# Retention layer with FFN on eight cores: sums of squares in bf16, and the FFN weight loads in one piece each

## The chip, the cores and the metric

One Trainium2 chip, eight cores. Each core runs the same program on its own share of the input and nothing is exchanged between them. The metric is the device time of the slowest core in microseconds (us); less is better.

## What is computed

The input x has the shape (2, 8192, 1024); d_model is 1024, there are 16 heads of 64, and the FFN is 4096 wide.

```python
xn = layernorm(x)
Q, K, V = (xn @ Wq + bq), (xn @ Wk + bk), (xn @ Wv + bv)      # 16 heads of 64
mask = where(i >= j, 0.99 ** (i - j), 0)
retained = ((Q @ K.T / 8) * mask) @ V                          # no softmax
normed = (retained - mean) * rsqrt(var + 1e-5) * gamma + beta  # over the 1024
s = (normed * sigmoid(xn @ Wg + bg)) @ Wo + bo
g = silu(gelu(xn @ w1 + b1) @ w2 + b2)
out = x + s * g
```

## The kernel before

**Shares and stages.** A core has 2048 positions of one sequence (four cores to a sequence) and the 3072 positions ahead of them, which it needs only for the state that enters its share. Stage 0 reads these 3072 positions (xpre), normalises them and builds the state [64 x 64 per head] from them, through the sums M and T. Stage 1 is the retention over the 2048 positions in eight groups of 256 (GRP), and leaves s in HBM (s_scr). Stage 2 is the FFN over the same eight groups, and writes the output.

**Stage 1.** For each group g of 0 to 7 the program is: stageM2(g), then stageE_pre(g+2), stageS(g), stageM1(g+1), stageE_fin(g+2), stageL(g) (lines 999 to 1028). stageM1 makes V and K by position (lines 526 and 543, 512 columns per matmul, one PSUM buffer pPJ), and Q and K transposed (line 564, 256 columns). stageM2 makes the gate (line 601 with WgS, then a sigmoid on ScalarE), the masked scores and the retained values by pairs of heads, kept as f32 in rsbS, and the next state. stageE loads x (line 484), makes the layer norm's statistics on VectorE (stageE_pre) and the normalised, transposed xn (stageE_fin). stageS makes mean and variance over the 1024 channels, which lie across partitions: line 706 sums rsbS and line 723 its squares, each with a column of ones as weights, eight matmuls accumulating into one row of pLATE. Both are f32. The squares come from ScalarE (line 720) and go to four f32 buffers in the space of AsS, so that square 4 overwrites square 0. Line 712 reads the first sum on VectorE, and a chain of small VectorE steps (lines 728 to 762) makes the reciprocal root. stageL normalises and multiplies by the gate (VectorE and GpSimd, lines 779 to 792), multiplies by Wo (line 799), copies to sstgS (line 810) and stores to s_scr (line 813, from GpSimd's DMA queue).

**Order and waits.** Every operation goes to one engine's program in the order in which it is added, and names tokens that it reads and writes. The program waits for the last writer of a token that is read, and for the last writer and all readers of one that is written; a DMA has landed when its semaphore says so. A DMA waits on the engine that issues it, in that engine's order. Each issuing engine has eight DMA semaphores in rotation, so its DMA number k also waits for number k - 8 to have landed.

**Weights.** Two big SBUF tensors, WB1 and WB2 (32768 bf16 columns each), hold Wk, Wv, Wq, Wg and Wo and the working buffers in stage 1, and w1 and w2 in stage 2. GpSimd's DMA queue casts w1 and w2 once from f32 to bf16 in HBM (w1b, w2b: lines 978 and 980), behind the loads of Wg and Wo. w1 is loaded into WB1 by SyncE: columns 0 to 24575 after stageM1(7) (line 1008, tokens w.k, w.v, w.q) and the other 8192 when Wg is free (line 1015, token w.g). w2 is loaded into WB2 by ScalarE in three pieces: a quarter between stageS(7) and stageL(7) (line 1019), a half after stageL(7) (line 1045), which waits among others for b.sstg, so for the last store of s_scr, and a quarter over Wo (line 1048). The last two share the token w.2b, so that the second waits for the first. w2S maps a column of w2 to its place.

**Stage 2.** Per group and half of the 4096: line 1073 multiplies xn by w1 (four quarters of 32 matmuls each, PSUM buffers pH0 and pH1 in turn), GELU on ScalarE (line 1084) frees each buffer and makes hT; then line 1098 multiplies hT by w2 into pY0 and pY1. After both halves: tanh, the products with s and the sum with x, and the store. Line 1073 reads the tokens w.1a or w.1b, line 1098 w.2a or w.2b.

**Start.** SyncE issues 16 small constants and tables (line 353), the ninth of them cpre, then the loads of xpre (line 829); the first of those is SyncE's DMA number 16 and waits for number 8, cpre.

## Time and profile before

| | us |
|---|---|
| runs shown | 1738.88 and 1819.37, median 1779.13 |
| the profiled execution | 1756.93 |
| its span, slowest core (core 2) | 1755.2 |
| spans of the eight cores | 1725.9 to 1755.2 |
| TensorE busy on core 2 | 1351.7 (77%) |
| VectorE, ScalarE, GpSimd busy | 469.5, 285.5, 146.4 |

The rows further down are of core 2 in that one execution. Times in the views by time count from the span's start. PE is TensorE, PEld its weight loads, DVE VectorE, ACT ScalarE, POOL GpSimd, SP SyncE; a q behind a name is that engine's sequencer, where DMAs are issued and waited for. A number in brackets is the idle time of the engine just before the row, with what ended it. PEclk is the granted share of the full TensorE clock of 2.4 GHz. Matmul ends are modelled, so of a run of matmuls the distance from start to start is the surer number.

### The profile page before, as it was taken

What the parts mean: (1) busy time and instruction counts of PE and PEld (TensorE: products, weight loads), DVE (VectorE), ACT (ScalarE), POOL (GpSimd) and SP (SyncE); (2) the same over time, 40 slices, a digit from 0 to 9 for tenths busy, and PEclk for the clock granted to TensorE, in tenths of its full rate; (3) what the DMA queues carried; (4) which work ended last, traced back from release to release, by engine and by line L of the source; (5) the groups of instructions that cost most, each with busy time, mean ns of one, the idle gap of its engine ahead of it and who ended that gap; (6) DMA issues with size and microseconds to landing.
All of it is one profiled execution on the core that took longest, in us unless ns stands there. A gap on an engine that the chain in (4) does not pass through costs nothing.

```text
span 1755.2 us, 21208 instructions; the slowest of 8 cores (1725.9 to 1755.2 us)
## 1 busy us (share of the span) xinstructions
PE 1351.7 (77%) x7527; PEld 714.7 (41%) x7594; DVE 469.5 (27%) x1196; ACT 285.5 (16%) x594; POOL 146.4 (8%) x144
## 2 busy tenths in 40 slices
PE   0499966886287776886877868866599999999993
PEld 0144323523134323333343234432266666666662
DVE  0774001344044234233442342334001110111011
ACT  0021210110010110202101102011122222222221
POOL 0000000001000101001001010010002211221122
PEclk9988776877569677697686777976699999999997
DMA  7331034999700000001000000062402101210120
GB/s 155 103 115 46 1 72 80 125 114 119 115 1 24 25 1 25 25 0 48 1 24 25 1 1 25 1 220 80 168 1 72 49 31 66 73 51 34 61 73 36
DMA packets 16333, 100.43 MB, mean 57 GB/s; under 512 B 3301, under 2 KB 3686, under 8 KB 11878
## 3 DMA queue, kind: packets, MB, share of 16 engines
q0 software_dynamic: 6144, 44.06, 14.4%
q1 hardware_dynamic: 9654, 46.62, 8.2%
q10 hardware_dynamic: 432, 8.39, 1.3%
q8 instruction: 63, 1.03, 0.2%
q14 instruction: 40, 0.33, 0.1%
HBM read 109.56 MB, written 33.55 MB: 82 GB/s over the span
## 4 chain that ended last, share of the span: by engine, by line
PE 69%; DVE 12%; DMA 7%; issue 6%; ACT 3%; POOL 2%; DVEq 1%; SPq 0%; ACTq 0%; POOLq 0%
PE pY L1098 12%; PE pH L1073 10%; PE pPJ L564 7%; PE pM L876 6%; PE pPJ L526 4%; PE pS L799 4%; PE pPJ L543 3%; PE pPJ L601 3%; DMA s_scr<-WB 3%; PE pRT L651 2%; PE pRT L665 2%; PE pLATE L723 2%; PE pM L904 2%; DVE WB L636 2%; POOL xg L1136 1%
## 5 line engine op out<-in xcount | busy, mean ns | idle before, releaser
L1073 PE MATMUL pH<-xnT,WB 128*128 128x256 bf16 x2048 | 230.0, 274 | 26.2 <-ACT hT L1084 25.3
L1073 PEld LDWEIGHTS pH<-xnT,WB 128*128 128x128 bf16 x2048 | 200.4, 98 | 57.2 <-issue 31.4
L1098 PE MATMUL pY<-WB,hT 128*128 128x512 bf16 x992 | 219.3, 379 | 1.7
L799 PE MATMUL pS<-WB 128*128 128x512 bf16 x248 | 102.1, 539 | 124.2 <-POOL WB L789 70.9
L1098 PEld LDWEIGHTS pY<-WB,hT 128*128 128x128 bf16 x1024 | 100.2, 98 | 117.4
L1130 DVE SCALAR_TENSOR_TENSOR xg<-pY,xg 128x1024 f32<-128x1024 f32 x16 | 19.6, 1225 | 468.7 <-ACT xg L1127 426.7
L1084 ACT ACTIVATE hT<-pH,b1Ts 128x256 bf16<-128x256 f32 x256 | 99.3, 480 | 209.6 <-PE pH L1073 209.6
L564 PE MATMUL pPJ<-xnT,WB 128*128 128x256 bf16 x1024 | 117.9, 276 | 12.3 <-DVE WB L555 12.3
L564 PEld LDWEIGHTS pPJ<-xnT,WB 128*128 128x128 bf16 x1024 | 93.7, 98 | 38.3 <-issue 16.3
L799 PEld LDWEIGHTS pS<-WB 128*128 128x128 bf16 x256 | 28.1, 116 | 191.6 <-issue 184.6
L876 PE MATMUL pM<-WB 128*128 128x512 bf16 x378 | 102.9, 435 | 0.5
L636 DVE TENSOR_TENSOR WB<-pSCB,maskS 128x256 bf16<-128x256 f32 x64 | 27.2, 425 | 247.8 <-PE pSCA L630 245.2
L789 POOL TENSOR_TENSOR WB<-WB 128x256 bf16<-128x256 f32 x32 | 23.1, 723 | 729.9 <-DVE WB L785 729.9
L526 PE MATMUL pPJ<-WB,xnT 128*128 128x512 bf16 x240 | 69.1, 446 | 14.7 <-DVE WB L555 12.3
L543 PE MATMUL pPJ<-WB,xnT 128*128 128x512 bf16 x256 | 59.5, 387 | 20.3 <-ACT WB L538 20.3
L1136 POOL TENSOR_TENSOR xg<-sld,xg 128x1024 f32<-128x1024 f32 x16 | 37.4, 2337 | 406.4 <-DVE xg L1133 354.9
L845 PE MATMUL pMR<-WB,cpreB 128*1 128x512 bf16 x48 | 16.8, 493 | 68.8 <-DVE WB L469 68.8
L876 PEld LDWEIGHTS pM<-WB 128*128 128x128 bf16 x384 | 41.6, 109 | 59.3 <-issue 56.4
L810 ACT COPY WB<-pS 128x512 f32<-128x512 f32 x32 | 18.7, 585 | 260.3 <-PE pS L805 215.1
L601 PE MATMUL pPJ<-xnT,WB 128*128 128x256 bf16 x512 | 58.6, 274 | 0.9 <-issue 0.8
L555 DVE TENSOR_SCALAR WB<-pPJ,kusS 128x1024 bf16<-128x1024 f32 x16 | 20.5, 1284 | 125.1 <-PE pPJ L550 125.1
L672 ACT COPY WB<-pRT 128x256 f32<-128x256 f32 x64 | 23.8, 372 | 180.0 <-PE pRT L665 180.0
(135 smaller groups left out, 1388.9 us busy)
## 6 DMA issues: line engine op xcount, KB each, us to landing
xg<-xpre SPq DMA_DIRECT2D x12, 1024.0 KB, 6.1
xg<-xseg SPq DMA_DIRECT2D x8, 1024.0 KB, 5.8
w1b<-w POOLq DMA_DIRECT2D x1, 8192.0 KB, 105.3
w2b<-w POOLq DMA_DIRECT2D x1, 8192.0 KB, 180.5
s_scr<-WB POOLq DMA_DIRECT2D x16, 512.0 KB, 2.9
xg<-xseg SPq DMA_DIRECT2D x16, 512.0 KB, 4.7
sld<-s_scr SPq DMA_DIRECT2D x16, 512.0 KB, 3.4
out<-sld POOLq DMA_DIRECT2D x16, 512.0 KB, 3.0
```

The source lines that it names most:

```text
L526: A("tensor", lambda e, it=it, dm=dm, ns=ns, gc=gc: e.matmul(pPJ[:, 512 * ns:512 * ns + 512], xnT[:, 2048 * dm + gc + 128 * it:2048 * dm + ...
L543: A("tensor", lambda e, it=it, dm=dm, ns=ns, gc=gc: e.matmul(pPJ[:, 512 * ns:512 * ns + 512], xnT[:, 2048 * dm + gc + 128 * it:2048 * dm + ...
L564: A("tensor", lambda e, wsl=wsl, dt=dt, dm=dm, half=half, gc=gc: e.matmul(pPJ[:, half:half + GRP], wsl(1024 * dm + 128 * dt, 128), xnT[:, ...
L601: A("tensor", lambda e, wsl=wsl, dt=dt, dm=dm, half=half, gc=gc: e.matmul(pPJ[:, half:half + GRP], wsl(1024 * dm + 128 * dt, 128), xnT[:, ...
L636: A("vector", lambda e, hh=hh, jb0ap=jb0ap: e.tensor_tensor(Pm[hh][:, 0:256], jb0ap, maskS[:, 0:256], ALU.mult), reads=[jb0t, "c.mask"], w ...
L651: A("tensor", lambda e, h=h, ro=ro, hh=hh: e.matmul(pRT[ro:ro + 64, 0:256] if ro == 0 else pRT[64:128, 0:256], VS[:, 64 * h:64 * h + 64], ...
L799: A("tensor", lambda e, it=it, dt=dt, ns=ns: e.matmul(pS[:, :], AsS[:, GRP * dt + 128 * it:GRP * dt + 128 * it + 128], WoS(1024 * dt + 512 ...
L876: A("tensor", lambda e, jt=jt, at=at, ns=ns, pM=pM, o=o: e.matmul(pM[:, 512 * ns:512 * ns + 512], XH(1024 * jt + 128 * at, 128), XH(1024 * ...
L1073: A("tensor", lambda e, dht=dht, dm=dm, sub=sub, pH=pH, gc=gc: e.matmul(pH[:, 256 * sub:256 * sub + 256], w1S(4096 * dm + 128 * dht, 128), ...
L1084: A("scalar", lambda e, dht=dht, lt=lt, sub=sub, pH=pH: e.activation(hT[:, 256 * lt:256 * lt + 256], pH[:, 256 * sub:256 * sub + 256], AF. ...
L1098: A("tensor", lambda e, lt=lt, dht=dht, ns=ns, it=it, pY=pY, half=half: e.matmul(pY[:, 512 * ns:512 * ns + 512], hT[:, 256 * lt + 128 * it ...
L1136: A("gpsimd", lambda e, sb=sb: e.tensor_tensor(scrB[:, :], sb[:, :], scrA[:, :], ALU.mult), reads=[stok, "b.scrA"], writes=["b.scrB"])
```

## The change

Three edits. The squares of stageS become bf16 with eight buffers of their own, in AsS, and are summed with a bf16 column of ones (ocbS), which is one constant more to load. The two loads of w1 become one, and the three of w2 one; both stand after stageL(7) in the program. Each weight has one token, w.1 and w.2, and w2 lies in WB2 in its own order.

```diff
+        ocbS = SB("ocbS", [128, 1], BF16)
...
-        def w2S(c0, n):
-            b, off = divmod(c0, 1024)
...
+        w2S = lambda c0, n: WB2[:, c0:c0 + n]
...
             ("c.ident", identS, ident_d), ("c.ocf", ocfS, ocf_d),
+            ("c.ocb", ocbS, ocb_d),
...
-                AsF = AsS.bitcast(F32)
                 for dt in range(NDM):
-                    j = dt % 4
-                    sqap = AsF[:, 256 * j:256 * j + 256]
-                    sqtok = ["b.As.%d" % (2 * j), "b.As.%d" % (2 * j + 1)]
+                    sqap = AsS[:, 256 * dt:256 * dt + 256]
                     A("scalar", lambda e, dt=dt, sqap=sqap: e.activation(
                         sqap, rsbS[:, GRP * dt:GRP * dt + GRP], AF.Square),
-                      reads=["b.rsb.%d" % dt], writes=sqtok)
+                      reads=["b.rsb.%d" % dt], writes=["b.As.%d" % dt])
                     A("tensor", lambda e, dt=dt, sqap=sqap: e.matmul(
-                        pLATE[0:1, 256:512], ocfS[:, :], sqap,
+                        pLATE[0:1, 256:512], ocbS[:, :], sqap,
...
-                if g == 6:
-                    A("sync", lambda e: e.dma_start(
-                        out=w1S(0, 24576), in_=w1b.ap()[:, 0:24576]),
...
-                if g == 7:
-                    A("sync", lambda e: e.dma_start(
-                        out=w1S(24576, 8192), in_=w1b.ap()[:, 24576:32768]),
-                      reads=["w.1hbm"], writes=["w.1b", "w.g", "b.T"],
-                      dma=True)
-                    A("scalar", lambda e: e.dma_start(
-                        out=WB2[:, 8192:16384], in_=w2b.ap()[:, 0:8192]),
...
-        A("scalar", lambda e: e.dma_start(
-            out=WB2[:, 16384:32768], in_=w2b.ap()[:, 8192:24576]),
-          reads=["w.2hbm"], writes=list(w2tl), dma=True)
-        A("scalar", lambda e: e.dma_start(
-            out=WB2[:, 0:8192], in_=w2b.ap()[:, 24576:32768]),
-          reads=["w.2hbm"], writes=["w.2b", "w.o"], dma=True)
+        A("sync", lambda e: e.dma_start(out=w1S(0, 32768), in_=w1b.ap()),
+          reads=["w.1hbm"],
+          writes=["w.1", "w.k", "w.v", "w.q", "w.g"]
+                 + ["b.M.%d" % at_ for at_ in range(NDM)] + ["b.T"], dma=True)
+        A("scalar", lambda e: e.dma_start(out=w2S(0, 32768), in_=w2b.ap()),
+          reads=["w.2hbm"],
+          writes=("w.2", "w.o", "r.mst", "r.mrow", "r.zB", "r.bvs")
+                 + tuple("xnh.%d" % j_ for j_ in range(NPT)) + WB2_A_TOKENS,
+          dma=True)
...
-                                  reads=["w.1a" if dm < 6 else "w.1b", "xnT"],
+                                  reads=["w.1", "xnT"], writes=[htok])
...
-                                         "w.2a" if dht < 8 else "w.2b"],
+                                  reads=["b.hT.%d" % lt, "w.2"], writes=[ytok])
```

WB2_A_TOKENS names b.sstg, b.Qs, b.Ks, b.V and b.Ku, among others.

## Rows read from the trace of the kernel before

**Rows 1.** Cores: span and mean granted TensorE clock, the slowest core.

```profile
core 2: 1755.2 us, clock 0.824
```

**Rows 2.** Page, the chain that ended last: shares of the span by line.

```profile
PE pY L1098 12%; PE pH L1073 10%; PE pPJ L564 7%; PE pM L876 6%; PE pPJ L526 4%; PE pS L799 4%; PE pPJ L543 3%; PE pPJ L601 3%; DMA s_scr<-WB 3%; PE pRT L651 2%; PE pRT L665 2%; PE pLATE L723 2%; PE pM L904 2%; DVE WB L636 2%; POOL xg L1136
```

**Rows 3.** Chain by time, end of group 0: start us, us, what.

```profile
440.12 33.37 DMA s_scr<-WB
```

**Rows 4.** Timeline of GpSimd: start us, us, engine, line, operation [idle before].

```profile
291.78 0.57 POOL L980 DMA_DIRECT2D w2b<-w  x1
```

**Rows 5.** DMA issues: queue, count, KB each, median us to landing.

```profile
w2b<-w POOLq DMA_DIRECT2D x1, 8192.0 KB, 180.5
...
WB<-w1b SPq DMA_DIRECT2D x1, 6144.0 KB, 22.0
WB<-w2b ACTq DMA_DIRECT2D x2, 2048.0 KB, 8.2
WB<-w2b ACTq DMA_DIRECT2D x1, 4096.0 KB, 14.5
```

**Rows 6.** Windows of line 723: stretch, PE busy, PEld busy, PEclk, DMA share, GB/s.

```profile
519.80:523.50 3.70, 3.61 (x16) 1.28 (x16) 1.00 0.01 2
634.80:640.30 5.50, 5.30 (x16) 1.64 (x16) 0.69 0.00 0
751.40:756.70 5.30, 5.14 (x16) 1.58 (x16) 0.70 0.00 0
...
1207.00:1211.00 4.00, 3.61 (x16) 1.28 (x16) 1.00 0.01 4
```

**Rows 7.** Chain by time, stageM1 behind stageS of group 2.

```profile
640.36 3.40 PE pPJ L526 x15
...
664.00 14.34 PE pPJ L564 x128
```

**Rows 8.** Timeline around line 723 of group 2, and line 799 of group 7.

```profile
626.52 1.33 ACT L720 ACTIVATE WB<-WB 128x256 f32<-128x256 f32 x4
...
634.90 5.30 PE L723 MATMUL pLATE<-WB,ocfS 128*1 128x256 f32 x16 [4.00 <-DVE WB L712]
...
638.53 1.17 PEld L723 LDWEIGHTS pLATE<-WB,ocfS 128*1 128x1 f32 x6 [0.30 <-issue]
...
1233.65 3.57 PE L799 MATMUL pS<-WB 128*128 128x512 bf16 x8 [0.82 <-ACT WB L810]
```

**Rows 9.** Line 1015 by itself: duration ns, first and last start us.

```profile
L1015 SPq DMA_DIRECT2D WB<-w1b x1: 327/327/327, 1175.3 to 1175.3; - x1
```

**Rows 10.** Timeline of the seam between stage 1 and stage 2.

```profile
1246.53 7.15 PE L1073 MATMUL pH<-xnT,WB 128*128 128x256 bf16 x64 [0.82 <-ACT WB L810]
1246.98 0.53 POOL L813 DMA_DIRECT2D s_scr<-WB  x1 [7.36 <-ACT WB L810]
1250.24 0.33 ACTq L1045 DMA_DIRECT2D WB<-w2b  x1
1264.79 0.33 ACTq L1048 DMA_DIRECT2D WB<-w2b  x1
1265.26 1.28 ACT L1084 ACT_TABLE_LOAD   x1 [18.88 <-DMA WB<-w2b]
1266.56 3.02 ACT L1084 ACTIVATE hT<-pH,b1Ts 128x256 bf16<-128x256 f32 x8
...
1268.27 9.64 PE L1073 MATMUL pH<-xnT,WB 128*128 128x256 bf16 x64 [14.59 <-ACT hT L1084]
...
1277.96 13.76 PE L1098 MATMUL pY<-WB,hT 128*128 128x512 bf16 x62
```

**Rows 11.** Chain by time, the start.

```profile
4.45 18.44 DMA cpreS<-cpre
22.94 16.61 DMA xg<-xpre
```

**Rows 12.** Timeline of SyncE at the start, one constant.

```profile
1.46 0.43 SPq L353 DMA_DIRECT2D ocfS<-ocfc  x1
```

More of the change, by code:

```diff
@@ L330, in build_nc @@
         w1S = lambda c0, n: WB1[:, c0:c0 + n]
-        def w2S(c0, n):
-            b, off = divmod(c0, 1024)
-            if b < 8:
-                pb = 8192 + 1024 * b
-            elif b < 24:
-                pb = 16384 + 1024 * (b - 8)
-            else:
-                pb = 1024 * (b - 24)
-            return WB2[:, pb + off:pb + off + n]
+        w2S = lambda c0, n: WB2[:, c0:c0 + n]
         for nm, dst, src in [
             ("c.ident", identS, ident_d), ("c.ocf", ocfS, ocf_d),
+            ("c.ocb", ocbS, ocb_d),
             ("c.orb", orbS, orb_d),
@@ L1006, in build_nc @@
                     stageM1(g + 1)
-                if g == 6:
-                    A("sync", lambda e: e.dma_start(
-                        out=w1S(0, 24576), in_=w1b.ap()[:, 0:24576]),
-                      reads=["w.1hbm"],
-                      writes=["w.1a", "w.k", "w.v", "w.q"]
-                             + ["b.M.%d" % at_ for at_ in range(NDM)],
-                      dma=True)
-                if g == 7:
-                    A("sync", lambda e: e.dma_start(
-                        out=w1S(24576, 8192), in_=w1b.ap()[:, 24576:32768]),
-                      reads=["w.1hbm"], writes=["w.1b", "w.g", "b.T"],
-                      dma=True)
-                    A("scalar", lambda e: e.dma_start(
-                        out=WB2[:, 8192:16384], in_=w2b.ap()[:, 0:8192]),
-                      reads=["w.2hbm"],
-                      writes=["w.2a", "b.Qs", "b.Ks", "b.V", "b.Ku",
-                              "r.zB", "r.bvs"]
-                             + ["xnh.%d" % j_ for j_ in range(8)],
-                      dma=True)
                 if g + 2 < NG:
@@ L1037, in build_nc @@
                       "p.LATE", "p.S"])
-        w2tl = (["w.2b", "w.o", "r.mst", "r.mrow", "b.sstg", "b.sqsb",
-                 "b.vR", "b.yR", "b.nmrR", "b.tA0", "b.tA1", "b.tB0",
-                 "b.tB1", "b.Pm00", "b.Pm01", "b.Pm10", "b.Pm11"]
-                + ["b.As.%d" % i_ for i_ in range(NDM)]
-                + ["b.Gt.%d" % i_ for i_ in range(NDM)]
-                + ["b.rsb.%d" % i_ for i_ in range(NDM)]
-                + ["xnh.%d" % j_ for j_ in range(8, NPT)])
-        A("scalar", lambda e: e.dma_start(
-            out=WB2[:, 16384:32768], in_=w2b.ap()[:, 8192:24576]),
-          reads=["w.2hbm"], writes=list(w2tl), dma=True)
-        A("scalar", lambda e: e.dma_start(
-            out=WB2[:, 0:8192], in_=w2b.ap()[:, 24576:32768]),
-          reads=["w.2hbm"], writes=["w.2b", "w.o"], dma=True)
+        A("sync", lambda e: e.dma_start(out=w1S(0, 32768), in_=w1b.ap()),
[7 more added lines that the diff above has]
+          dma=True)
         _p3 = ExitStack()
@@ L1078, in build_nc @@
                                     stop=(dm == NDM - 1), skip_group_check=True),
-                                  reads=["w.1a" if dm < 6 else "w.1b", "xnT"],
-                                  writes=[htok])
+                                  reads=["w.1", "xnT"], writes=[htok])
                         for sub in range(4):
```

4 lines of the change are left out of this document (1 added, 3 removed).

## Prediction

> **What bounds the kernel now.** I read the cores first: core 2 is the slowest, at 1755.2 us with a mean granted clock of 0.824 [rows 1]. All cores do the same work on other data, so one core's trace can be argued from. Then the chain of waits: TensorE (PE) lines lead it, and the change's line 723 is among them with 2% of the span, some 37 us over eight groups [rows 2]. PE executes in program order, and within a group of 256 positions its order is stageM2, stageS, stageM1 of the next group, the transposes, stageL. So whatever PE spends in line 723 pushes the next group, unless something later waits for a fixed point in time. There is one such point: in group 0 the chain sits 33.37 us in the first store of s_scr, which waits behind the cast of w2 on GpSimd's DMA queue [rows 3]. That cast was issued at 291.78 [rows 4] and takes 180.5 us to land [rows 5], so it lands at 472.3, whatever group 0 does. Third I read the seam between attention and FFN, where the loads of w1 and w2 lie, and fourth the start; their rows come below with parts B and C.
>
> **Part A, the sums of squares in bf16.** Line 723 has eight matmuls per group, and each shows as two records of 256 columns, 16 in all. In a group at full clock the 16 take 3.61 us, 0.226 us for one: the stretches at 519.80 and 1207.00, granted clock 1.00 [rows 6]. The clock there is at its upper level, 2.4 GHz; in the other stretches shown the mean is 0.69 to 0.70, a mix of that level and 1.2 GHz, and the 16 take 5.14 to 5.30 us. Of groups 1 to 7, three are of the first kind and four of the second (four of the seven are shown, the first and the last among them). Group 0 is left out: its gain is swallowed by the cast, which lands no earlier [rows 3 to 5].
>
> After the change each product is one bf16 matmul of 256 columns. The nearest row is line 564, the same length in bf16 at full clock: 128 in 14.34 us, 0.112 us each [rows 7]. Eight take 0.90 us, so a group at full clock gains 3.61 - 0.90 = 2.7 us. At 1.2 GHz the nearest row is line 799, 512 columns: 8 in 3.57 us, 0.446 each [rows 8]; half of it, 0.22 for 256 columns, is an estimate from that row, and eight take 1.8 us. In such a group the clock rises while line 723 is still running: PE had worked without a gap from 634.90, and the last six weight loads follow closely from 638.53 on, so it rose about 3.7 us after the line began [rows 8]. I let it rise at the same moment after the change. Then 3.7 - 1.8 = 1.9 us of slow clock fall on the value projection (line 526) that follows, which now runs at the upper level throughout, 15 matmuls in 3.40 us [rows 7]. That costs half of 1.9, 0.95 us. Gain: 5.2 - 1.8 - 0.95 = 2.5 us. Sum: 3 x 2.7 + 4 x 2.5 = 18.1 us.
>
> Bounds of A. If the projection stays fast, the four gain 5.2 - 1.8 = 3.4 each, 21.7 in all. If the whole first pass of line 526 (16 x 0.227 = 3.6 us) turned slow, it would lose 3.6, the four gain nothing (5.2 - 1.8 - 3.6), and 7.5 is left. I take 18.1, because in the row the clock rises inside an unbroken stretch, and line 526 keeps it unbroken.
>
> What does not change: PE waits 4.00 us before line 723 for the VectorE read of line 712, which comes late because stageE_pre's statistics stand ahead of it [rows 8]. This stays, and it also covers the squares: ScalarE makes four in 1.33 us [rows 8], the eight bf16 buffers need no second round, and all eight are made in under 3 us. The stall of the second four squares on PE goes, but it was ScalarE's and off the path.
>
> **Part B, the loads of w1 and w2.** The load of w1 looks as if it moved behind stageL(7), but SyncE waits by tokens, not by place: the latest is w.g, whose last reader is the gate projection (line 601) of group 7. The second half of w1 has that same wait today and is issued at 1175.3 [rows 9]. Nothing else that SyncE issues stands between; its next loads, x and s of FFN group 0, are issued behind both halves today too, and are used only at the end of that group. So one load of 8192 KB starts at about 1175. At the rate of the 6144 KB load, 22.0 us [rows 5], it takes 29.3 us and lands at 1205, 41 us before line 1073 starts at 1246.53 [rows 10]. Cost nothing; its cover is the rest of group 7, and beyond that each microsecond costs one.
>
> w2 is different. Today a quarter comes early, and after stageL(7) ScalarE issues 4096 KB at 1250.24 (when the last s_scr store, issued at 1246.98, has landed) and 2048 KB at 1264.79. The second shares the token w.2b with the first, so ScalarE stands still until the first has landed; the GELUs are queued behind it. The table load starts at 1265.26, the first GELU at 1266.56, and PE, which had filled both pH buffers by 1246.53 + 7.15 = 1253.7, waits 14.59 us and resumes at 1268.27 [rows 10]. Its next 64 matmuls take 9.64 instead of 7.15 us, 2.5 us lost to the clock after the idle time; line 1098 starts at 1277.96.
>
> After the change there is one issue at 1250.24, behind the same s_scr store, and ScalarE is free at 1250.6: table load 1.28 us, eight GELUs 3.02 us [rows 10]. The first four are done by 1253.5, so PE runs on, and the first half's line 1073 is finished at 1253.7 + 7.15 = 1260.9. Then line 1098 waits for all of w2. 8192 KB at the rate of the 6144 KB load: 22.0 x 8192/6144 = 29.3 us, landing at 1279.5. So line 1098 starts 1.6 us later than today, after 18.6 us of idle, and I charge it the same 2.5 us for the clock, now paid there instead of in line 1073. B = +4.1 us. The stall is thus not removed: it moves from ScalarE's GELU to PE's wait for w2.
>
> Bounds of B: the loads took 8.2, 14.5 and 22.0 us for 2048, 4096 and 6144 KB [rows 5]. The smallest step gives 22.0 + 6.3 = 28.3, four times the smallest load 32.8. With the clock loss between nothing and twice 2.5: +0.6 to +10.
>
> A rule of the Trainium skill speaks against this part: the page "DMA: Bandwidth & Descriptors", section "Rules for kernel authors", wants a DMA issued early and waited for late, and the change issues a quarter of w2 later. By that rule alone the quarter's time would be lost; the trace agrees only in part, since most of the 18.88 us that ScalarE stood still ahead of its table load [rows 10] came from having two late loads, one behind the other. The same page's "Specifications" give about 358 GB/s for HBM per core; by it w2 would take some 23.4 us (an estimate) and the sum would be some 6 us lower, but the 6144 KB load ran at 286 GB/s.
>
> **Part C, one more constant.** It stands ahead of cpre, for whose landing the first load of xpre waits: cpre is issued at 4.45 and takes 18.44 us, then xpre takes 16.61, and all that follows starts there [rows 11]. One issue of such a table is 0.43 us [rows 12]. Its packets lie ahead in the queue: 18.44 us for the ninth table is at most 2.0 for one. I take 1.0, bounds 0 (the transfers may be waiting for GpSimd's traffic anyway) and 2.0.
>
> **Sum.** The profiled execution took 1756.93 us around its span of 1755.2. 1756.93 - 18.1 + 4.1 + 1.0 = 1743.9, 0.7% less. The median of the runs shown, 1779.13, is the mean of 1738.88 and 1819.37; the sum starts from the profiled time, which lies 18 us above the lower. Own range: 1756.9 - 21.7 + 0.6 = 1736 to 1756.9 - 7.5 + 10 + 2 = 1761.
>
> **Rivals.**
> (1) The clock eats part A: the fp32 products were what brought the clock up, and line 526 pays in the four mixed groups. 7.5 instead of 18.1: 1754.5. For it: a granted clock of 0.69 in line 723 [rows 6] and the upper level right after it. Against: the projection is just as unbroken. 0.17.
> (2) w2 comes faster. By the smallest step from the smallest load, 8.2 + 3 x 6.3 = 27.1 us, B is +1.9 and the time 1741.7; hidden altogether (landing by 1260.9) it would be 1756.9 - 18.1 - 17.1 + 1.0 = 1722.7. Against: 4096 and 6144 KB ran at the same rate. 0.10.
> (3) Slower: w1 is not free until stageL(7) ends, and both loads start near 1247. 16384 KB through the same engines take 58.6 us, so both have landed near 1307; line 1073 starts about there, line 1098 14.3 us later, at 1321, 43 us after today's. 1756.9 - 18.1 + 43 + 1 = 1783. It begins to cost where w1 lands after 1246.5, and the whole turns slower than before from 13 us beyond. Against: the issue at 1175.3 with the same token. 0.06.
> (4) Part A's gain is waited away, as in group 0: 1756.9 + 4.1 + 1.0 = 1762. Against: the DMA share in the stretches of line 723 after group 0 is 0.01 and less [rows 6]. 0.05.
> The forecast itself: 0.62.
>
> **How the numbers follow.** The likeliest gives 1744. All cases named lie within 2% of the profiled time (1721.8 to 1792), about what a measurement of this kernel can tell from no change; the signs are mostly faster, the size is small. Outside lie only a w2 that is hidden with part A at its upper bound, case (3) with a slower transfer, and the scatter of runs: 0.08 faster, 0.85 same, 0.07 slower. The range starts at the own range's 1736 less the 18 us between the profiled execution and the lower run, 1718, and ends near case (3), because the two runs shown lie 80 us apart: 1718 to 1780.
>
> **What would show it.** Line 723 with 64 records instead of 128, under 2 us per group and its granted clock 0.5 in the groups that are mixed now; line 526 below 1.00 just behind it. One issue of w1 at the end of line 601 of group 7, landed before line 1073. One issue of w2, GELUs at once after it, PE idle some 18 us ahead of line 1098 rather than 14.6 in line 1073. Group 1's start unmoved, behind the cast. Wrong would make it: w1 landing after line 1073 could start, w2 taking over 33 us, or a slow clock through the whole projection.

## The result, and the profile after

The changed kernel takes 1726.13 us, the median of its runs (1721.85 to 1867.25); beside them the kernel before takes 1749.24. The ratio of the times is 0.9885, with a 95% interval of 0.9845 to 0.9926; it leaves out the runs above 1800 us, two of each kernel (in the changed kernel, all cores of one die had a granted clock of 0.74 to 0.81 in them). So the change gains 1.15%, within the 2% that a measurement of this kernel tells from no change. The forecast of no clear change holds; its ratio, 1743.9/1756.93 = 0.9926, is the upper end of the interval. By the ratio the gain is some 20 us (13 to 27), where 13 were forecast. Compared like with like it is 13 to 16 us, and the next paragraphs say why.

The profiled execution of after took 1743.87 us, 13.1 us less than the profiled execution of before. It lies 18 us above the median because cores 2 and 3 begin the value projection of group 0 some 20 us later than the other six cores (at 287 to 291 us, the others at 265 to 270). The profile of before shows the same two cores in the same position. The cause is their clock in the start: in both profiles cores 2 and 3 have a granted clock of 0.81 from 84 to 198 us and again from 205 to some 244 us, where the other six cores go between 1.00 and 0.50. Windows of that stretch in after, core 2 and then core 0: busy time (instructions) of PE, PEld, DVE, ACT and POOL, then granted clock, DMA share and GB/s:

```profile
84.00:198.00 114.00, 111.03 (x419) 45.26 (x425) 58.25 (x178) 23.97 (x27) 0.00 (x0) 0.81 0.19 65
84.00:198.00 114.00, 107.13 (x479) 46.07 (x478) 58.74 (x181) 28.12 (x35) 0.00 (x0) 0.97 0.19 65
```

In the 14 traces of this study the cores that start late are exactly those with such a stretch: one pair of neighbours (2 and 3, or 6 and 7) in seven traces, both pairs in one, none in six. Below, such a pair is called a late pair. What decides it, no run shows; it comes and goes with one and the same kernel (after has it, e11 does not).

The timed runs fall apart in the same way. Below 1800 us five runs of before lie at 1738.88 to 1742.52 and three at 1755.95 to 1757.88; the median, 1749.24, lies in the gap between them. Of after eight lie at 1721.85 to 1729.41 and one at 1736.66, and in that one cores 6 and 7 have a mean clock of 0.828, the others 0.835 to 0.845. (That before's three have a late pair is inferred from their times.) Without a late pair the medians are 1739.95 and 1725.75, 14.2 us apart; in e11, on another chip, it is 16.1 us; the two profiles, both with cores 2 and 3 late, are 13.1 us apart. The ratios below are to all such runs of before, with and without a late pair in differing shares, so differences of some tenths of a per cent between two of them say little. Means over the eight cores are given beside core 2 wherever a size matters.

The page of after, its span and its chain that ended last [rows 2]. The sums of squares (line 713 now) are no longer among the lines named:

```profile
span 1742.1 us, 21166 instructions; the slowest of 8 cores (1708.4 to 1742.1 us)
...
PE pY L1064 13%; PE pH L1040 9%; PE pPJ L557 7%; PE pM L866 6%; PE pPJ L519 4%; DMA s_scr<-WB 4%; PE pPJ L594 3%; PE pPJ L536 3%; PE pS L789 3%; PE pRT L644 2%; PE pRT L658 2%; PE pM L894 2%; DMA cpreS<-cpre 2%; DMA WB<-w2b 2%; DVE WB L629 2%
```

The core that the rows of before showed [rows 1]:

```profile
core 2: 1739.7 us, clock 0.829
```

Windows of line 713 on core 2 of after: stretch, its sum and PE busy, PEld busy, granted clock, DMA share, GB/s. They answer to [rows 6]:

```profile
519.60:521.50 1.90, 1.86 (x8) 0.88 (x8) 0.50 0.00 0
632.10:634.00 1.90, 1.86 (x8) 0.88 (x8) 0.50 0.00 0
744.10:745.90 1.80, 1.69 (x8) 0.78 (x8) 0.61 0.00 0
...
1191.60:1193.00 1.40, 1.15 (x8) 0.63 (x8) 1.00 0.01 3
```

There are eight records where there were sixteen, 1.15 to 1.86 us where there were 3.61 to 5.30. A clock of 0.50 is the lower level, 1.2 GHz, throughout. The groups did not keep their kind: the stretch at 519, at 1.00 in before, is at 0.50 in after.

Windows of the first pass of the value projection (line 519), right behind line 713 of group 2 and the same pass of a later group:

```profile
634.00:639.00 5.00, 3.87 (x15) 1.59 (x16) 0.87 0.00 0
1089.00:1094.00 5.00, 3.40 (x15) 1.49 (x16) 1.00 0.00 0
```

In group 2 the pass pays for part of the gain: 3.87 us for the 15 matmuls that took 3.40 before [rows 7], at 0.87 instead of the upper level.

The chain of waits of core 2 of after: start us, us, what. The first two answer to [rows 11], the third to [rows 3]:

```profile
4.91 28.88 DMA cpreS<-cpre
33.85 6.61 DMA xg<-xpre
...
438.93 34.37 DMA s_scr<-WB
```

cpre takes 10.4 us longer to land, xpre 10.0 us less, so the start ends where it did. Group 0's store lands at 473.30 (473.49 in before): group 0 still ends with the cast of w2.

The seam on core 2 of after, a timeline in the form of [rows 10], and below it the load of w1 by itself and the DMA issues with their time to landing, in the form of [rows 9] and [rows 5]:

```profile
1228.30 16.22 PE L1040 MATMUL pH<-xnT,WB 128*128 128x256 bf16 x128 [0.93 <-ACT WB L800]
1228.65 0.53 POOL L803 DMA_DIRECT2D s_scr<-WB  x1 [7.38 <-ACT WB L800]
1232.84 0.34 ACTq L1013 DMA_DIRECT2D WB<-w2b  x1
1234.12 1.28 ACT L1050 ACT_TABLE_LOAD   x1 [6.07 <-PE pH L1040]
1235.42 1.57 ACT L1050 ACTIVATE hT<-pH,b1Ts 128x256 bf16<-128x256 f32 x4
...
1260.11 15.36 PE L1064 MATMUL pY<-WB,hT 128*128 128x512 bf16 x62 [15.58 <-DMA WB<-w2b]
1275.30 14.14 PE L1040 MATMUL pH<-xnT,WB 128*128 128x256 bf16 x128
```

```profile
L1009 SPq DMA_DIRECT2D WB<-w1b x1: 327/327/327, 1160.7 to 1160.7; - x1
```

```profile
WB<-w1b SPq DMA_DIRECT2D x1, 26.4
WB<-w2b ACTq DMA_DIRECT2D x1, 26.8
```

w1 is issued once and lands at 1187, 41 us before its first matmul. The GELUs follow the single issue of w2 at once, and PE waits 15.58 us ahead of line 1064: one wait in the place of another.

**Where the time went.** Both profiles were cut at the same places on PE, start to start, and averaged over the eight cores (us):

| stretch | before | after | difference | forecast |
|---|---|---|---|---|
| start to the value projection of group 0 | 273.5 | 273.0 | -0.5 | +1.0 |
| from there to the gate projection of group 1 | 187.3 | 186.5 | -0.8 | 0 |
| gate projection of group 1 to that of group 7 (six groups) | 691.7 | 674.2 | -17.5 | -15.4 |
| gate projection of group 7 to the first line H (1073, now 1040) | 78.3 | 75.1 | -3.2 | -2.7 |
| first line H to first line Y (1098, now 1064) | 30.1 | 31.6 | +1.5 | +1.6 |
| first line Y to the end | 477.6 | 479.5 | +1.9 | +2.5 |
| whole span | 1738.5 | 1720.0 | -18.5 | -13.0 |

The forecast's -18.1 for part A is split here by groups: two at full clock (2.7) and four mixed (2.5) in the six, one at full clock in group 7. On core 2 alone the six groups give -15.0 and group 7 -3.1, together -18.1. The mean core gains 18.5 us and the time less, because the time is that of the slowest core and the cores are further apart: the six groups take 688.5 to 694.7 us by core in before and 670.5 to 682.6 in after. The 682.6 are those of core 3, which gains only 9.5 us there and is the slowest in after, where core 2 was in before.

### The profile page after: what moved, and what is told of

The parts are those of the page before. It is cut to its first block, busy times and chain, and to the rows that moved or that the text cites. A ratio compares the mean times of both kernels' runs of the same rounds, so it can differ in the third digit from the quotient of the medians.

```text
span 1742.1 us, 21166 instructions; the slowest of 8 cores (1708.4 to 1742.1 us)
## 1 busy us (share of the span) xinstructions
PE 1341.3 (77%) x7530; PEld 710.9 (41%) x7530; DVE 469.4 (27%) x1196; ACT 282.7 (16%) x594; POOL 147.0 (8%) x144
## 3 DMA queue, kind: packets, MB, share of 16 engines
q0 software_dynamic: 6144, 44.06, 14.4%
## 4 chain that ended last, share of the span: by engine, by line
PE 67%; DVE 12%; DMA 8%; issue 6%; ACT 3%; POOL 2%; DVEq 1%; SPq 0%; ACTq 0%; POOLq 0%
PE pY L1064 13%; PE pH L1040 9%; PE pPJ L557 7%; PE pM L866 6%; PE pPJ L519 4%; DMA s_scr<-WB 4%; PE pPJ L594 3%; PE pPJ L536 3%; PE pS L789 3%; PE pRT L644 2%; PE pRT L658 2%; PE pM L894 2%; DMA cpreS<-cpre 2%; DMA WB<-w2b 2%; DVE WB L629 2%
## 5 line engine op out<-in xcount | busy, mean ns | idle before, releaser
L1064 PE MATMUL pY<-WB,hT 128*128 128x512 bf16 x1024 | 225.0, 381 | 17.9 <-DMA WB<-w2b 17.9
L1040 PEld LDWEIGHTS pH<-xnT,WB 128*128 128x128 bf16 x2048 | 199.2, 98 | 42.6 <-issue 18.1
L789 PE MATMUL pS<-WB 128*128 128x512 bf16 x256 | 107.7, 544 | 123.8 <-POOL WB L779 66.2
L557 PE MATMUL pPJ<-xnT,WB 128*128 128x256 bf16 x1024 | 119.5, 279 | 12.3 <-DVE WB L548 12.3
L557 PEld LDWEIGHTS pPJ<-xnT,WB 128*128 128x128 bf16 x1024 | 94.8, 99 | 38.8 <-issue 16.3
L519 PE MATMUL pPJ<-WB,xnT 128*128 128x512 bf16 x256 | 77.1, 469 | 12.8 <-DVE WB L548 12.3
L536 PE MATMUL pPJ<-WB,xnT 128*128 128x512 bf16 x256 | 57.8, 379 | 20.0 <-ACT WB L531 20.0
L594 PE MATMUL pPJ<-xnT,WB 128*128 128x256 bf16 x512 | 61.4, 283 | 0.2 <-ACT WB L601 0.2
L594 PEld LDWEIGHTS pPJ<-xnT,WB 128*128 128x128 bf16 x512 | 47.9, 101 | 14.2 <-issue 3.0
```

Of the source, the lines that this page charges most:

```text
L519: A("tensor", lambda e, it=it, dm=dm, ns=ns, gc=gc: e.matmul(pPJ[:, 512 * ns:512 * ns + 512], xnT[:, 2048 * dm + gc + 128 * it:2048 * dm + ...
L536: A("tensor", lambda e, it=it, dm=dm, ns=ns, gc=gc: e.matmul(pPJ[:, 512 * ns:512 * ns + 512], xnT[:, 2048 * dm + gc + 128 * it:2048 * dm + ...
L557: A("tensor", lambda e, wsl=wsl, dt=dt, dm=dm, half=half, gc=gc: e.matmul(pPJ[:, half:half + GRP], wsl(1024 * dm + 128 * dt, 128), xnT[:, ...
L594: A("tensor", lambda e, wsl=wsl, dt=dt, dm=dm, half=half, gc=gc: e.matmul(pPJ[:, half:half + GRP], wsl(1024 * dm + 128 * dt, 128), xnT[:, ...
L789: A("tensor", lambda e, it=it, dt=dt, ns=ns: e.matmul(pS[:, :], AsS[:, GRP * dt + 128 * it:GRP * dt + 128 * it + 128], WoS(1024 * dt + 512 ...
L1040: A("tensor", lambda e, dht=dht, dm=dm, sub=sub, pH=pH, gc=gc: e.matmul(pH[:, 256 * sub:256 * sub + 256], w1S(4096 * dm + 128 * dht, 128), ...
```

## The experiments

All ratios are to the kernel before, with 95% intervals; "six groups", "H to Y" and the like are the stretches of the table, as means over eight cores.

**e1, the squares alone** (parts A and C on the kernel before):

```
-                    sqap = AsF[:, 256 * j:256 * j + 256]
+                    sqap = AsS[:, 256 * dt:256 * dt + 256]
...
-                        pLATE[0:1, 256:512], ocfS[:, :], sqap,
+                        pLATE[0:1, 256:512], ocbS[:, :], sqap,
...
+            ("c.ocb", ocbS, ocb_d),
```

> Only the bf16 squares and their constant; the five weight loads stay as before. My theory: line 723 costs about 1.6 us per group instead of 4.7, the value projection behind it takes no more than it did in total, and group 0's gain is lost behind the cast; seven groups give about 20 us, so a ratio of 0.988 (0.985 to 0.992), and the seam stays as before, 30 us from the first line 1073 to the first line 1098. Rival, the clock pays it back: the projection (23.9 us per group before) grows by about 1.5 to 3 us and the ratio is 0.995 or more.

Measured 0.9877 (0.9843 to 0.991). Six groups 677.9, H to Y 31.1. The squares carry the whole gain (without a late pair 1729.7 us against 1744.2, medians of two runs each).

**e2, the loads alone** (part B on the kernel before):

```
-        A("scalar", lambda e: e.dma_start(
-            out=WB2[:, 16384:32768], in_=w2b.ap()[:, 8192:24576]),
...
+        A("scalar", lambda e: e.dma_start(out=w2S(0, 32768), in_=w2b.ap()),
```

> Only the loads: w1 in one piece, w2 in one piece, squares as before. My theory: ScalarE's wait is traded for PE's wait for w2; 31.6 us instead of 30.1 from the first H matmul to the first Y matmul, some 2 us more behind it for the clock, so +3.4 us, ratio 1.002 (0.998 to 1.006), and w1 costs nothing. Rival, the loads are where the change gains (fewer issues, one ScalarE stall gone): ratio 0.994 or less.

Measured 1.0007 (0.9974 to 1.004). From the first line H to the end 508.5 us, 507.7 in before: the new arrangement of the loads gains nothing. It costs 0.8 us here and 3.4 in after, where the forecast had 4.1.

**e3, w2's two late loads with a token each** (on the kernel before). This asks what the wait that part B moved was worth:

```
-        w2tl = (["w.2b", "w.o", "r.mst", "r.mrow", "b.sstg", "b.sqsb",
+        w2tl = (["w.2b", "r.mst", "r.mrow", "b.sstg", "b.sqsb",
...
-          reads=["w.2hbm"], writes=["w.2b", "w.o"], dma=True)
+          reads=["w.2hbm"], writes=["w.2c", "w.o"], dma=True)
...
-                                         "w.2a" if dht < 8 else "w.2b"],
+                                         "w.2a" if dht < 8 else
+                                         "w.2b" if dht < 24 else "w.2c"],
```

> The kernel before, with the last two loads of w2 on tokens of their own, so that ScalarE issues both at once and does not stand still; nothing else. My theory: the early quarter serves line 1098 until the half lands, some 14.5 us after its issue; from first H to first Y 14.4 us instead of 30.1, no idle time over 2 us and no slow clock behind it: -15 us, ratio 0.991 (0.988 to 0.995). Rival, the two loads share the engines and the half lands only with the quarter, near 22 us: PE then waits some 8 us in line 1098 and the ratio is 0.995 or more.

Measured 0.9904 (0.9866 to 0.9942). The seam on core 2, a timeline:

```profile
1248.30 0.33 ACTq L1045 DMA_DIRECT2D WB<-w2b  x1
1248.65 0.46 ACTq L1048 DMA_DIRECT2D WB<-w2b  x1
1249.25 1.28 ACT L1084 ACT_TABLE_LOAD   x1 [4.50 <-PE pH L1073]
1252.26 7.15 PE L1073 MATMUL pH<-xnT,WB 128*128 128x256 bf16 x64 [0.21 <-ACT hT L1084]
1259.24 13.98 PE L1098 MATMUL pY<-WB,hT 128*128 128x512 bf16 x64
```

Both issues go out within 0.4 us, and PE goes from line 1073 to line 1098 without a stop: H to Y falls from 30.1 to 14.5. So the 14.59 us of [rows 10] were the shared token and nothing else, and the early quarter of w2 is what lets PE start while the rest comes.

**e4, e1 and e3 together** (the two edits above):

> The squares of the change with the loads of the run above: what the change would be without its whole-w2 wait. My theory: the two gains add, -20 and -15, ratio 0.980 (0.976 to 0.984) to the kernel before and some 18 us under the changed kernel. Rival, they overlap, since both wait for the same store of s_scr: ratio 0.986 or more.

Measured 0.9804 (0.9772 to 0.9836), six groups 673.0, H to Y 16.5. The two gains add (0.9877 x 0.9904 = 0.978), and this beats both kernels. (One run is without a late pair: 1714.7 us, 29.5 below before.)

**e5, w1's load behind the last stage-1 store** (on the changed kernel):

```
-                 + ["b.M.%d" % at_ for at_ in range(NDM)] + ["b.T"], dma=True)
+                 + ["b.M.%d" % at_ for at_ in range(NDM)] + ["b.T", "b.sstg"], dma=True)
```

> The changed kernel with one more token, that of the last s_scr store, on the load of w1, so that it really starts after stageL(7), beside w2. It puts a price on the cover that the prediction claimed. My theory: w1 and w2 share the engines, both land some 58 us after the issue, line 1040 starts there and line 1064 14 us later: +42 us against the changed kernel, ratio 1.012 (1.006 to 1.018) to the kernel before. Rival, w1 is served first and lands after 30 us: +15 us or so, ratio 0.997.

Measured 1.0068 (1.0051 to 1.0085). That lies in the expected range by luck alone; the mechanism is a miss, and not the experiment meant. The load of w2 writes b.sstg too, so it waited for w1's instead of running beside it. Core 2, a timeline:

```profile
1207.69 0.33 SPq L1009 DMA_DIRECT2D WB<-w1b  x1
1236.49 0.34 ACTq L1013 DMA_DIRECT2D WB<-w2b  x1
1236.56 15.78 PE L1040 MATMUL pH<-xnT,WB 128*128 128x256 bf16 x128 [33.34 <-DMA WB<-w1b]
1265.90 16.32 PE L1064 MATMUL pY<-WB,hT 128*128 128x512 bf16 x64 [13.56 <-DMA WB<-w2b]
```

One after the other, the loads take 28.7 and 29.3 us. Group 7 to line H is 30.7 us longer than in after, and the time with it: w1's cover is real, and beyond it each microsecond costs about one.

**e10, both loads together** (on the changed kernel), the experiment e5 was meant to be:

```
-          reads=["w.1hbm"],
+          reads=["w.1hbm", "s_scr.7.1"],
```

> The changed kernel with the load of w1 waiting for the last store of s_scr through another token, so that w1 and w2 are issued together and not one behind the other. The prediction's case (3): both share the engines, both land near 57 us after the issue, line 1040 starts there and line 1064 14 us later; from the start of group 7's gate to line 1064 +42 us against the changed kernel, ratio 1.012. If w1 is served first, as when w2 waited for it: line 1040 31 us later, line 1064 29 us later, 1.006.

Measured 1.0101 (1.0051 to 1.0151). Core 2, DMA issues with their time to landing, and the timeline:

```profile
WB<-w1b SPq DMA_DIRECT2D x1, 50.2
WB<-w2b ACTq DMA_DIRECT2D x1, 50.4
```

```profile
1251.30 17.05 PE L1040 MATMUL pH<-xnT,WB 128*128 128x256 bf16 x128 [54.60 <-DMA WB<-w1b]
1268.40 13.76 PE L1064 MATMUL pY<-WB,hT 128*128 128x512 bf16 x62
```

Issued on two queues, they land 0.2 us apart after 50 us (50 to 54 over the eight cores), where one alone took 24.5 to 29.0 in after. This is the rule of the Trainium skill, page "DMA: Bandwidth & Descriptors", section "Issuing engines are not separate DMA queues": loads issued by different engines run on the same sixteen DMA engines and interleave. The trace agrees. From the gate projection of group 7, line H starts 55 us later than in after and line Y 40, as expected (42).

**e7, w2 in two halves with a token each** (on the changed kernel):

```
-        A("scalar", lambda e: e.dma_start(out=w2S(0, 32768), in_=w2b.ap()),
+        A("scalar", lambda e: e.dma_start(
+            out=w2S(0, 16384), in_=w2b.ap()[:, 0:16384]),
...
+          reads=["w.2hbm"], writes=["w.2z"], dma=True)
...
+                                  reads=["b.hT.%d" % lt, "w.2" if dht < 16 else "w.2z"],
```

> The changed kernel with w2 in two halves, issued one behind the other without a wait, each with its token. My theory that line 1064 waits for the whole of w2: it now waits only for the first half, some 15 us after the issue, so PE waits 3 to 4 us instead of 18: -14 us and 1 to 2 us of slow clock saved, ratio 0.980 (0.976 to 0.984). Rival, the halves land together: no gain, 0.988.

Measured 0.9873 (0.9837 to 0.9908): the time misses the expectation. The trace shows the mechanism all the same. Chain of waits of its slowest core, core 3:

```profile
1219.90 3.88 DMA s_scr<-WB
1223.85 16.23 DMA WB<-w2b
1240.21 16.38 PE pY L1068 x64
```

PE starts line Y when the first half has landed, after 16.2 us instead of 28.4 on that core in after. H to Y is 19.7 us (31.6 in after, 29.1 in e11 below), and from line H to the end the mean core takes 498.8 us, 10 less than in e11. In the ratio the late pairs hide the 10 us. The four runs without one have a median of 1715.6 us, 25.9 below before on that chip, where the change itself gains 14 to 16; that comparison runs across chips.

**e11, the changed kernel again**, on the same chip as e8, e9 and e10:

> The changed kernel again, on the same chip as the three others, to compare them without the chip between. 0.9885 (0.984 to 0.993).

Measured 0.9863 (0.9803 to 0.9923). Six groups 673.2 (674.2 in after), H to Y 29.1 (31.6), start 268.2 (273.0). The last two differ between executions of one kernel by as much as the forecast's terms for them: the start by the late pair, which e11 lacks, and H to Y by the load of w2, 21.7 to 25.6 us by core in e11 and 24.5 to 28.4 in after. The six groups differ by 1.0.

**e6, every square's matmul twice, and e9, one in eight** (both on the changed kernel). They ask what the time in line 713 is worth:

```
+                    for k2 in range(2):
+                        A("tensor", lambda e, dt=dt, sqap=sqap, k2=k2: e.matmul(
...
+                            start=(dt == 0 and k2 == 0),
...
-                    vR, pLATE[0:1, 256:512], 1.0 / DM, tR,
+                    vR, pLATE[0:1, 256:512], 0.5 / DM, tR,
```

> The changed kernel with each matmul of the squares made twice (the scale halved, the result the same): eight more bf16 matmuls of 256 columns per group on PE. If PE in line order sets the pace and the clock rises at its own time, each group gets 0.9 us longer, 6 us in seven groups, ratio 0.992. If the eight more all run at the slow clock and nothing comes back behind them: 1.8 us per group, 12 us, ratio 0.995. If line 713 is not on the path: nothing, 0.9885.

```
+                    if dt == NDM - 1:
+                        A("tensor", lambda e, sqap=sqap: e.matmul(
...
+                            start=True, stop=True,
```

> The changed kernel without seven of the eight matmuls of the squares (the variance is then that of one block of channels alone, so the output is another). It is the far end of part A. If PE time in line order were all: 1.4 us less per group, 10 us in seven groups, 0.983. My theory of the clock as in the prediction, that it rises at its own time: a bit less than half of it comes back as slow clock in the value projection, 5 to 6 us, 0.986. If the clock rises with the work done: nothing or a loss, 0.989 and more.

Measured 0.987 (0.9853 to 0.9886) for e6 and 0.9799 (0.9724 to 0.9874) for e9. More squares did not make the kernel slower, and of e6's three cases only the last, no cost, fits. e9 lies below all three of its values, though its wide interval holds two of them. Groups by line of core 2: busy us and mean ns of one, then the idle time ahead and what ended it. First e6, then e11, then e9:

```profile
L519 PE MATMUL pPJ<-WB,xnT 128*128 128x512 bf16 x256 | 64.0, 407 | 12.8 <-DVE WB L548 12.3 <-DVE state L958 0.5
...
L714 PE MATMUL pLATE<-WB,ocbS 128*1 128x256 bf16 x128 | 21.0, 335 | 16.5 <-DVE WB L705 16.5
```

```profile
L519 PE MATMUL pPJ<-WB,xnT 128*128 128x512 bf16 x240 | 64.7, 424 | 15.4 <-DVE WB L548 12.3 <-issue 1.8 <-DVE state L956 0.9
...
L713 PE MATMUL pLATE<-WB,ocbS 128*1 128x256 bf16 x64 | 11.9, 336 | 16.8 <-DVE WB L705 16.8
```

```profile
L519 PE MATMUL pPJ<-WB,xnT 128*128 128x512 bf16 x240 | 71.9, 460 | 15.2 <-DVE WB L548 12.3 <-issue 1.6 <-DVE state L957 0.9
...
L714 PE MATMUL pLATE<-WB,ocbS 128*1 128x256 bf16 x8 | 2.5, 308 | 17.7 <-DVE WB L705 17.7
```

The fewer squares stand ahead of it, the longer one matmul of the value projection takes: 407, 424, 460 ns. Per group of the six (us, mean over cores; the granted clock where it was read out):

| kernel | line of the squares | its clock | first pass behind it | its clock | value and key projections | squares + projections |
|---|---|---|---|---|---|---|
| before | 4.69 | 0.79 | 3.57 | 1.00 | 23.86 | 28.55 |
| e6, twice | 2.99 | 0.67 | 3.59 | 0.995 | 22.28 | 25.27 |
| e11, the change | 1.66 | 0.64 | 4.13 | 0.87 | 23.31 | 24.97 |
| e9, one in eight | 0.34 | | 4.62 | 0.785 | 24.68 | 25.02 |

From 3.0 us of squares down to 0.3 the sum stays within 0.3 us: what is taken out ahead of the projections comes back in them as slow clock. The gain of the change lies wholly in the step from before to e6: the squares give up 1.7 us there, and the projections, far from paying, become 1.6 us shorter (their second pass, taken up below). That step changes the type of the squares as well as the time that they take, and no run parts the two.

Over a whole group the change is not the best of the three: the six groups take 670.5 us in e6, 673.2 in e11 and 670.2 in e9. The difference lies in stageL (27.44, 28.20 and 27.52 us per group), taken up below. The timed runs without a late pair point the same way: 1717.6 us in e9 and 1726.1 in e11, on one chip.

**e8, five matmuls of 512 columns put into the wait between the two sums** (on e4, groups 0 to 5), to hold the clock up:

```
+                if g < 6:
+                    for k3 in range(5):
+                        A("tensor", lambda e, k3=k3: e.matmul(
+                            pS[:, :], identS[:, :], WvS(512 * k3, 512),
+                            start=True, stop=True, skip_group_check=True),
+                          reads=["c.ident", "w.v"], writes=["p.S"])
```

> The squares of the change with the loads on tokens of their own, and five more bf16 matmuls of 512 columns (a product that nobody reads) in groups 0 to 5, where PE waits 2 to 4 us for VectorE between the two sums. They cost nothing if they fit the wait. Theory that the slow clock in the line of squares and in the first value projection comes from this wait: both run at the upper level, 0.4 + 0.55 us per group, and some more if the second projection keeps its clock too; six groups, 6 to 10 us, ratio 0.976 (0.973 to 0.980) to the kernel before. Rival, the clock is set by what lies before (the heads): no gain, 0.980, or up to 5 us lost where the matmuls do not fit, 0.983.

Measured 0.9765 (0.9697 to 0.9833), against e4's 0.9804 (0.9772 to 0.9836): not to be told apart. The filler raised the clock in the squares to 0.885 (1.25 us) and in the first pass to 0.934 (3.92 us), but the second pass of the value projection lost it again, at 0.79 and 4.70 us (0.90 and 4.14 in e4). Squares and projections together take 24.81 us, in e4 24.87: the theory of the wait holds in part for the clock and not for the time. The six groups take 669.9 us, 3.1 less than e4's, and that comes from stageL (27.39 us per group against 28.24).

**e12, a second staging buffer for the s_scr stores** (on e4), the version that the chain of waits points to:

```
-                        A("scalar", lambda e, ns=ns: e.copy(
-                            sstgS[:, 512 * ns:512 * ns + 512], pS[:, :]),
-                          reads=["p.S"], writes=["b.sstg"])
+                        stg = sstgS if it == 0 else xg23[:, 0:1024]
+                        gtok = ["b.sstg"] if it == 0 else ["b.sstg1", "xg2"]
+                        A("scalar", lambda e, ns=ns, stg=stg: e.copy(
+                            stg[:, 512 * ns:512 * ns + 512], pS[:, :]),
+                          reads=["p.S"], writes=gtok)
...
-                        in_=sstgS[:, :]),
...
+                        in_=stg[:, 0:1024]),
...
```

> The squares of the change, the loads of w2 on tokens of their own, and a second staging buffer for the store of s_scr, in space that is idle in this stage, so that the copy of the second 128 positions does not wait for the store of the first. It tests the point in time at which group 0's gain is said to be lost. My theory: the wait of 33 us behind the cast goes altogether, since the cast lands long before group 1 stores; 32 us in group 0, and 0.8 to 1 us per group in stageL where the fast third pass ran into that store: 0.9804 less 0.022, ratio 0.958 (0.953 to 0.963). Rival, the cast is what group 0 waits for one way or another (its traffic slows the later loads, or the store of group 1 waits): ratio 0.972 or more.

Measured 0.9494 (0.9474 to 0.9514), 1652.11 us: the fastest of all, and more than expected. The end of group 0 on core 2, chain of waits, of e4 and then of e12:

```profile
432.53 35.44 DMA s_scr<-WB
468.83 3.57 PE pS L798 x8
472.94 7.32 PE pPJ L603 x64
```

```profile
423.24 3.57 PE pS L798 x8
427.29 0.59 ACT xg L811
428.02 1.89 PE pS L798 x8
430.22 7.12 PE pPJ L603 x64
```

With the second buffer PE passes the end of group 0 without the 35 us. The stores themselves still wait: on core 2 the cast of w2 lands at 451.9 us and the two stores of group 0 at 453.1 and 454.3. From the gate projection of group 0 to that of group 1 the mean falls from 148.3 to 116.2. The six groups gain another 19.3 us (673.0 to 653.7), nearly all in stageL (28.24 to 25.19 per group), where each group had waited for its first store to land ahead of the last Wo pass. I had put that at 0.8 to 1 us per group; it was 3.05.

## Why the prediction was right, and where its sizes were off

**Group 0 keeps nothing of the squares: right.** The store of s_scr lands at 473.30 where it landed at 473.49 [rows 3], and the gate projection of group 1 starts on core 2 at 478.2 instead of 478.3. In all 14 traces, on every core, that store lands 0.7 to 2.3 us after the cast, and e12 shows what made PE wait for it: without the wait for the staging buffer the 35 us are gone. Rival (4), the same in the other groups, is false: the six keep 17.5 us.

**Part A, 18.1 us: right on core 2, some 2.6 low on the mean core.** It was 18.1 on core 2 and 17.5 + 3.2 = 20.7 on the mean. The line's durations came out as worked out: 1.15 to 1.86 us against 0.9 and 1.8. But per group of the six four terms stand where the forecast had two (mean over cores):

| term | forecast | measured |
|---|---|---|
| line of the squares | 5.2 to 1.8 mixed, 3.6 to 0.9 at full clock; mean -3.2 | -3.06 |
| first pass of the value projection | +0.95 in four of six, +0.63 | +0.55 |
| second pass, and the second of the key projection | 0 | -0.95 (5.02 to 4.35, 3.89 to 3.61) |
| stageL | 0 | +0.81 (27.38 to 28.19) |

The step that failed is that the clock's account closes with the first pass. (The division into groups at full clock and mixed groups did not last either, as the stretch at 519 shows.) In before the second pass ran at a granted clock of 0.73; in after it ran at 0.86. Group 2 of before on core 2, a window of line 526 in the columns used above:

```profile
651.00:657.50 6.50, 5.25 (x15) 1.93 (x16) 0.74 0.00 0
```

That pass takes 5.25 us of PE time for what took 3.40 at full clock in the first [rows 7]; I had read the first pass, in the chain, and had not looked at the second. In after the lower level falls in the squares and the first pass instead, and less of it in the second. In stageL it goes the other way. The last three Wo passes (line 799, now 789) of group 3 on core 2, timeline of before and then of after:

```profile
814.19 3.57 PE L799 MATMUL pS<-WB 128*128 128x512 bf16 x8 [0.82 <-ACT WB L810]
819.12 3.57 PE L799 MATMUL pS<-WB 128*128 128x512 bf16 x8 [0.82 <-ACT WB L810]
823.92 1.89 PE L799 MATMUL pS<-WB 128*128 128x512 bf16 x8 [0.82 <-ACT WB L810]
```

```profile
805.71 3.57 PE L789 MATMUL pS<-WB 128*128 128x512 bf16 x8 [0.82 <-ACT WB L800]
810.47 1.89 PE L789 MATMUL pS<-WB 128*128 128x512 bf16 x8 [0.82 <-ACT WB L800]
815.83 3.26 PE L789 MATMUL pS<-WB 128*128 128x512 bf16 x8 [3.16 <-ACT WB L800]
```

The second of the three is at the upper level in after and ends 1.7 us sooner, but the copy into the staging buffer has to wait for the first store, so PE waits 3.16 instead of 0.82 us, and the last pass is slow again. From the start of the first to the end of the last it is 11.6 us in before and 13.4 in after. e12, which takes the wait for the store away, brings stageL to 25.19. Why stageL stays at 27.4 to 27.5 in e6, e8 and e9 and rises to 28.2 with eight bf16 squares and no filler stays open; where the clock's changes fall in time is the likely cause, but nothing here shows it.

**Rival (1), the clock eats part A: false in size, but its mechanism is there.** e6 and e9 show it for the part of the line below 3 us, where it takes back everything. The step from before to the change begins at 4.69 us, and giving up the upper 1.7 us of it cost nothing behind it: there the projections even became 1.6 us shorter. So the projection is not immune, as "just as unbroken" had it; that the gain was kept because the fp32 squares were longer than what the projections' clock needed of them is a reading of these four kernels: neither bf16 squares of 3.0 to 4.7 us nor shorter fp32 ones were tried. The Trainium skill, page "TensorE: Matmul & The Clock Gate", "Part 1: The HAM clock gate", says that the gate follows how busy PE has been. The first pass agrees, at 1.00, 0.995, 0.87 and 0.785 as the squares get shorter; the second pass of before, at 0.73 behind the longest squares, is not explained by it.

**Part B, +4.1 us: the right mechanism, a little too dear.** The wait was traded as described: GELUs at once behind one issue, then 15.58 us of PE waiting for w2 (18.6 forecast). The step that failed is the rate of the load, taken from the 6144 KB row: w2 took 26.8 us on core 2 and 24.5 to 28.4 over the cores, not 29.3. Rival (2) in its mild form, 27.1 us, had that right. Line Y's first 64 matmuls and line H together lost some 3.5 us to the clock (16.22 against 14.3 in line H, 15.36 against 13.76 in line Y; 2.5 forecast). In sum +3.4 on the mean of after, +0.4 + 2.4 on core 2, +1.2 in e11, +0.8 in e2. The early quarter that the change gives up was worth little in before, because the shared token wasted it; with the token split (e3) H to Y is 15.6 us shorter. The forecast named the shared token but did not price the version that keeps the quarter and drops the token.

**w1 free: right.** Issued at 1160.7 with the end of group 7's gate projection, landed at 1187, needed at 1228. e5 takes the cover away and line H starts 31 us later; in e10, which is rival (3) built, line Y starts 40 us later than in after and 38 later than in before, counted from the gate projection of group 7. Rival (3)'s 43 was too high by the rate: two loads at once took 50.4 us on core 2, not 58.6.

**Part C, +1.0 us: mis-sized, it costs about nothing.** On core 2 cpre and xpre together took 35.05 us in before and 35.49 in after, and the value projection of group 0 starts at 290.8 instead of 290.6; the lower bound was right. The row of cpre was not typical: on four of before's eight cores cpre already took 24.4 to 26.3 us. The start varies more between executions, with the cores that start late: 268.2 to 268.7 us on the mean without any, 272.3 to 274.0 with a pair, 277.1 with two.

**The time, 1744 against 1726.** The sum stood on the profiled execution of before, 1756.93, in which cores 2 and 3 start late. Executions without a late pair are 17 us shorter in before (1739.95) and 18 in after (1725.75 against 1743.87). That is nearly the whole distance between 1744 and 1726. The prediction saw that its execution lay 18 us above the lower run and did not ask why; the granted clock of the start, core by core, shows it. Compared like with like the gain is 13 to 16 us, 13.0 forecast. On core 2 it is 15.5: part A as forecast, B 2.8 instead of 4.1, C 0.2 instead of 1.0, and 0.3 ahead of group 1. That the two profiles lie just 13.1 us apart is partly luck, since another core is the slowest in after.

## What to carry to other kernels

Before a saving on PE is costed, look for points fixed in time (here a cast on the store's queue, and a store's landing behind one staging buffer): ahead of them it is lost, and taking the waits behind the staging buffer away (e12 against e4: 32 us in group 0 and 18 in the six groups) was worth more than twice the saving. Two late loads on one issuing engine need a token each, or the engine's compute stands behind the first load (e3, 1%). When dense work is taken out behind an idle wait, read the granted clock of the next three stretches, not of the next one. Before two executions are compared, read the granted clock of every core in the same stretch: here a pair of cores with 0.81 in the start moved the time by more than the change did.

## What the runs showed of the hardware

- Taking work away from PE behind a wait can be worth nothing: 2.99, 1.66 and 0.34 us of squares gave 25.27, 24.97 and 25.02 us for the squares and the projections together (e6, e11, e9), and 670.5, 673.2 and 670.2 us for the six groups.
- Two loads of 8192 KB on two queues, issued together, landed 0.1 to 0.2 us apart after 50 to 54 us on the eight cores of e10, 308 to 335 GB/s for both. One by itself took 21.7 to 30.6 us, 274 to 387 GB/s (after, e2, e5, e6, e9 and e11). In e11, on the chip of e10, the two loads at different times add up to 46 to 54 us by core: issuing them together saved nothing.
- A store on the queue of a cast in flight landed 0.7 to 2.3 us after the cast on every core of the 14 traces; the cast took 176 to 184 us.
- With one more small table ahead of it, cpre lands 28.5 to 29.3 us after its issue on all cores of after; in before it is 18.2 to 18.9 on four cores and 24.4 to 26.3 on the other four. The load behind it takes 4.7 to 7.0 us instead of 8.1 to 17.4, so both end near 40 us either way. The landing time of a small load says little about its own size here.
- A granted clock of 0.81, between the two levels, stood on a pair of neighbouring cores for 119 to 154 us of the start in eight of the 14 traces, and such a core reached the value projection of group 0 at 283 to 291 us, the others at 264 to 272. In the FFN, where all eight cores run dense matmuls, it was 1.00 on every core from the second group to the last 60 us.
